# The fetch of the experts' answers is issued by the block behind the experts

## The edit

The semaphores of the ring of answers move into `Answers`, so that they outlive the block of the experts. The waits for the last ten writes and the fetches leave the ends of SyncE's and ScalarE's programs in the expert block, and stand at the start of these engines' programs in the next block. In `linear`, one memset of VectorE moves behind the first chunk's addition.

```diff
 class Answers:
+    NY = 10
     def __init__(self, k, name, space):
...
-        self.sems = self.s_back + [self.s_sum, self.s_x]
+        self.s_out = [sem(f"out{b}") for b in range(self.NY)]
+        self.sems = self.s_back + [self.s_sum, self.s_x] + self.s_out
+
+    def sent_out(self, engine, i):
+        if i >= 0:
+            engine.wait_ge(self.s_out[i % self.NY], 16 * (i // self.NY + 1))

     def fetch(self, engine, j):
         k = self.k
+        for i in range(k.NT - self.NY, k.NT):
+            self.sent_out(engine, i)
         rows_of_all = self.src[j * k.N:(j + 1) * k.N, :].rearrange("(p t) d -> p t d", t=k.T)
         for c in range(k.C):
             engine.dma_start(self.back[:, c, j], rows_of_all[:, c * CT:(c + 1) * CT, :]).then_inc(self.s_back[c], 16)
...
 def experts(...):                 # sync
-                for i in range(NT - NY, NT):
-                    sent_out(sp, i)
-                given.fetch(sp, 0)
...                                # scalar
-                for i in range(NT - NY, NT):
-                    sent_out(act, i)
-                given.fetch(act, 1)
...
 def linear(k, r, taken):
             @block.sync
             def _(sp):
+                taken.fetch(sp, 0)
...
             @block.scalar
             def _(act):
+                taken.fetch(act, 1)
...
             @block.vector
-                v.memset(rows[:, :, P:P + 1], 1.0)
                 for c in range(C):
                     taken.onto_x(dve, c)
+                    if c == 0:
+                        v.memset(rows[:, :, P:P + 1], 1.0)
...
 def softmax_mixer(...):           # sync and scalar
+            if taken:
+                taken.fetch(sp, 0)
...
+            if taken:
+                taken.fetch(act, 1)
```

More of the change, by code:

```diff
@@ L1445, in experts @@
     NT = k.NT
-    NB, NY, NH, LEAD = 12, 10, 3, 4
+    NB, NY, NH, LEAD = 12, given.NY, 3, 4
     slots, answers = k.slots[name], given.src
@@ L1480, in experts @@
         s_ld = [sem(f"load{b}") for b in range(NB)]
-        s_out = [sem(f"out{b}") for b in range(NY)]
+        s_out, sent_out = given.s_out, given.sent_out
         s_tx, s_xT, s_wc, s_g, s_h1, s_hT, s_y, s_yw = (
@@ L1490, in loaded @@
             engine.wait_ge(s_ld[i % NB], 16 * (i // NB + 1))
-        def sent_out(engine, i):
-            if i >= 0:
-                engine.wait_ge(s_out[i % NY], 16 * (i // NY + 1))
         def values(engine, row, i, m, top_value):
```

## What the kernel has to compute

```python
gate = softmax(xf @ gate_w + gate_b)              # layer 0; layer 1 has no bias and silu(x@wg)*(x@wu)
topv, topi = top_k(gate, 2)
combine = (one_hot(topi, 8) * (topv / topv.sum(-1))[..., None]).sum(1)
for e in range(8):
    h = relu(xf @ w1[e] + b1[e])
    acc = acc + (h @ w2[e] + b2[e]) * combine[:, e, None]
x = x + acc                                        # then layer norm and the next layer's mixer:
x = x + linear_attention(layernorm(x))             # behind layer 0's experts
x = x + softmax_attention_with_decay(layernorm(x)) # behind layer 1's experts
```

## Where the time went without the edit

| what | us |
|---|---|
| kernel, median of 3 (lowest, highest) | 1301.67 (1301.02, 1302.93) |
| the profiled execution: its time / its span | 1299.63 / 1297.9 |
| VectorE busy, GpSimd busy in the span | 850.0, 608.6 |

### Its profile

One profiled execution on the slowest core, in us unless ns is written; L12 is line 12 of the kernel. 1 busy time (PEld: TensorE's weight loads), 2 busy tenths in 40 slices (PEclk: granted clock), 3 DMA queues, 4 the chain that ended last, 5 costly groups with the idle time before them and its releaser, 6 DMA issues. The chain is left out here.

```text
span 1297.9 us, 25543 instructions
## 1 busy us (share of the span) xinstructions
PE 1076.5 (83%) x8297; PEld 705.9 (54%) x8306; DVE 850.0 (65%) x2811; ACT 697.4 (54%) x1333; POOL 608.6 (47%) x918
## 2 busy tenths in 40 slices
PE   7877777779499463999469999869968999899998
PEld 3222332326499352999446777624436777644544
DVE  6699999996677456676487777445567777730201
ACT  4786656645155321333158888648847887532311
POOL 4489889881764536754346555010217665100000
PEclk9799999999699775899779999979979999999999
DMA  2999000012157301311200000023420000000000
GB/s 65 188 186 186 1 1 1 1 65 82 52 148 203 92 1 60 77 50 44 82 1 3 3 2 3 2 60 97 164 94 2 3 3 3 2 1 1 17 0 17
DMA packets 89154, 66.80 MB, mean 51 GB/s; under 512 B 15438, under 2 KB 74844, under 8 KB 89020
## 3 DMA queue, kind: packets, MB, share of 16 engines
q1 hardware_dynamic: 83324, 53.65, 18.9%
q0 software_dynamic: 4544, 9.38, 2.1%
q10 hardware_dynamic: 1152, 2.10, 0.4%
HBM read 36.52 MB, written 28.59 MB: 50 GB/s over the span
## 5 line engine op out<-in xcount | busy, mean ns | idle before, releaser
L797 PE MATMUL bank<-moe_weights,ident 128*128 128x512 f32 x256 | 129.2, 628 | 46.4 <-POOL moe_weights L1092 44.4
L1092 POOL TENSOR_TENSOR moe_weights<-moe_weights 128x1024 f32<-128x1024 f32 x64 | 150.7, 2355 | 35.4 <-DVE moe_weights L986 34.7
L986 DVE TENSOR_TENSOR_SCAN moe_weights<-bank,state,dBx 128x512 f32<-128x512 f32 x128 | 157.3, 1271 | 2.2
L2746 DVE CUSTOM_DVE_ANT_0 decay_below<-bank,decay_q_mask 128x256 bf16<-128x256 f32 x256 | 96.4, 421 | 37.5 <-PE bank L2551 36.8
L1547 POOL DMA_INDIRECT moe_answers<-moe_yw,moe_xg x78 | 83.0, 1064 | 75.9 <-DVE moe_yw L1737 41.0
L2746 DVE CUSTOM_DVE_ANT_0 window_below<-bank,window_q_mask 128x192 bf16<-128x192 f32 x256 | 80.1, 354 | 38.5 <-PE bank L2551 37.2
L797 PEld LDWEIGHTS bank<-moe_weights,ident 128*128 128x128 f32 x256 | 45.2, 193 | 104.5 <-POOL moe_weights L1092 67.4
L2683 ACT ACTIVATE moe_back<-bank 128x512 f32<-128x512 f32 x128 | 76.3, 598 | 33.6 <-PE bank L2566 33.0
L897 ACT ACTIVATE bank<-moe_weights,A 128x512 f32<-128x512 f32 x128 | 83.2, 683 | 19.0 <-DVE moe_weights L986 17.4
L1633 PE MATMUL bank<-moe_xgT,moe_wac 128*128 128x128 f32 x624 | 86.0, 283 | 0.0
L1648 PE MATMUL bank<-moe_weights,moe_hT 128*128 x624 | 81.9, 275 | 0.0
(11 more groups left out here) (496 smaller groups left out, 2774.1 us busy)
## 6 DMA issues: line engine op xcount, KB each, us to landing
moe_slots<-blank SPq DMA_DIRECT2D x16, 1040.0 KB, 17.9
deep_rows<-token_weights SPq DMA_DIRECT2D x32, 256.0 KB, 3.8
moe_xg<-moe_slots SPq DMA_DIRECT2D x78, 65.0 KB, 2.0
moe_weights<-in_moe_w SPq DMA_DIRECT2D x16, 256.0 KB
moe_weights<-in_moe_w SPq DMA_DIRECT2D x1, 2048.0 KB, 8.7
moe_weights<-in_moe_wu SPq DMA_DIRECT2D x8, 256.0 KB
moe_back<-moe_answers SPq DMA_DIRECT2D x8, 256.0 KB, 5.3
moe_back<-moe_answers ACTq DMA_DIRECT2D x8, 256.0 KB, 6.1
```

What stands on the lines that cost most here:

```text
L797: last = nc.tensor.matmul(sum_bank(hh)[:], k.ident[:], hC[:, u % 2, hh, :], start=(n == 0), stop=(n == NS - 1))
L986: v.tensor_tensor_scan(h[:, u % 2, hh, :], decay_bank(u, hh)[:], dBx[:, u % 2, hh, :], state[:, n, hh:hh + 1], ALU.mult, ALU.add).then_inc ...
L1092: g.tensor_tensor(hC[:, u % 2], h[:, u % 2], Cs[:, u % 2, None, :].to_broadcast([P, H, CW]), ALU.mult).then_inc(q_hC, 1)
L2746: last = nc.vector.tensor_tensor_reduce(out=below[:, 2 * g + j, :], in0=bank[g % 2][:, j * HW:(j + 1) * HW], in1=q_mask[:], scale=-1.0, sc ...
```

## A guess before measuring

The prediction took the way from the last scattered answer to the next block's first sum as the bound. Exposed fetches of +3.7 and +4.7 us, together +8.4 us, gave 1310.1 us, range 1306.5 to 1312.5.

## On the chip

New time over old: 1.0066, so slower.

The kernel after took 1310.09 us (median of 10 runs, 1307.42 to 1312.19) against 1300.64 us (median of 10, 1298.87 to 1306.04): ratio 1.0066, 95% interval 1.0051 to 1.008. It is slower by 6.6 to 10.4 us.

What follows compares the result with a forecast made beforehand.

Steps and rivals of the forecast that it cites:

- GpSimd's drain, not the waits for the last writes, sets the release: First block's end: SyncE and ScalarE free at 439.5 us, GpSimd's drain ends at 441.95; most of 3.1 us saved is slack.
- The drain is long by the number of scatters, not by the fetches' traffic: At block ends, GpSimd's drain takes about 0.08 us per scatter since the drain before, so the drains should stay.
- The fetch is exposed: Behind each expert block, the fetch starts only at the release, delaying the first sum: +3.7 us first, +4.7 us second.
- Later chunks land ahead of their turn: In the blocks behind the experts, later chunks land before the normalisation chain needs them: nothing added, nothing won back.
- The strongest way to the other side: At both block ends, fetch traffic stretches the drain: release about 4 us earlier, time about 1301.3 us; no separate chance given.

## Looking back

### Why the prediction was right

**The cause of the slowdown.** The change made the kernel 9.45 us slower (1300.64 to 1310.09 us) because the fetch of the answers used to fly under the meeting of the engines at the block's end, and now starts when that meeting is over, while the meeting itself comes no earlier. With the first two of the four chunks fetched in the expert block again, and the other two left in the next block, the kernel took 1300.54 us (ratio 0.9997, interval 0.9987 to 1.0006): the whole loss was the exposed landing of the first two chunks.

**GpSimd's drain, not the waits for the last writes, sets the release: right.** The prediction said that SyncE and ScalarE stood ready at 439.5 us, that GpSimd's drain ended only at 441.95 us, and that most of the 3.1 us taken off their road was slack. After the change the release came 8.1 and 8.4 us behind the start of the last scatter, as before (8.2 and 8.4). With three drains of GpSimd added in its loop over the tiles, in the kernel before, its last drain was short and the two queues were last: the release came 6.0 us behind the start of the last scatter.

**The drain is long by the number of scatters, not by the fetches' traffic: right here, with a limit, and on one reading that does not hold.** The prediction drew 0.08 us for every indirect DMA since the last drain from three drains. Two of them give it (5.6 us for 67, 5.9 us for 71). The third does not: the drain with 4 scatters behind it ended 0.5 us after GpSimd's last work, which is 0.125 us each, and that work was not a scatter; from the end of the last scatter (329.57 us) it was 1.6 us. That drain is a case of the limit below. In the kernel after, with no fetch in flight, they took 8562 and 7772 ns, against 8552 and 7767 ns. A drain added where no scatter was in flight took 2346 ns for 28 scatters and 2674 ns for 32, 84 ns each, and cut the last one from 5.6 and 5.9 us after the last scatter's end to 3.3 and 3.2 us. The limit: with 13 behind it a drain took 1.8 to 3.6 us from the last scatter's end instead of 1.1, the longer ones while other DMAs ran. Of drains, the Trainium skill's VectorE: DVE Perf Modes, section The DRAIN you can't avoid, says that those put in by the runtime are constant, about 12 ns, on all five engines. The drains of this kernel's meetings are the program's own: at the second meeting SyncE's and ScalarE's took 7 to 14 ns, a like size, but GpSimd's at the block's end took 8552 and 7767 ns.

**The fetch is exposed: right; the landing was sized too small, and a gain was left out.** The prediction added +3.7 us at the first boundary and +4.7 at the second. Up to the first sum they were +4.3 and +5.2: the first chunk took 4.4 and 4.8 us to land instead of the 3.9 and 4.5 read from before, and on ScalarE's queue 0.4 us passed from the release to the issue instead of 0.3. At the first boundary, 1.0 us came back where the prediction said that nothing would: of VectorE's first addition onto x and GpSimd's second sum of answers, which overlap, the addition used to start second and took 1.74 us; now it starts first and takes 0.69 us. That leaves +3.3 and +5.1 us, 8.4 together, as the predicted sum; that it came out to the tenth is luck, as the terms' errors cancelled. So is the hit on the time itself, 1310.09 us for 1310.1: the kernel before took 1300.64 us in ten runs, 1.0 us less than the 1301.67 that the forecast started from, and the change cost 9.45 us, 1.0 more than the 8.4. The traces do not show that last 1.0 us at the boundaries, and its cause is open. With the change behind the first expert block alone the kernel took 1303.89 us, +2.7 us on the kernel beside it.

**Later chunks land ahead of their turn: right for the last two, not for the second at the first boundary.** With the last two of the four chunks fetched behind the release, both boundaries were 26.8 and 15.8 us long, as in the kernel before. The second chunk landed at about 450.2 us, when GpSimd, at 450.15 us, was ready for it. VectorE, which had the normalisation of the first chunk to do, did not wait for it, and the 1.0 us that came back there may hang on this lateness: the times fit it, and no run tests it alone.

**The strongest way to the other side** was, in the prediction's words, that the fetch traffic does stretch the drain, so that moving them would bring the release forward. They did not: without the fetches the drains kept their length to 10 ns.

### What to carry to other kernels

Before taking a wait off an engine's road to a meeting of all engines, look up who arrives last, in the drains' own rows: they are not counted as busy and show in no group. If another engine is last, the wait was free, and a transfer that was issued ahead of the meeting had its latency hidden for nothing; issue ahead of it at least the pieces that the next block wants first. Where GpSimd issues many indirect DMAs, look at its next drain too: here it paid for them there again.

### What the runs showed of the hardware

GpSimd's drain cost 84 ns for each indirect DMA since its last one, with all of them landed (28: 2346 ns, 32: 2674 ns), and the same rate fits the drains with 39, 67 and 71 behind them (3.3, 5.6 and 5.9 us after the last scatter's end). With 13 or fewer it does not: those ended 1.6 to 3.6 us after it. One more drain ahead of the loop over the tiles was free in the second expert block and not in the first: there GpSimd was behind with its scatters, and the last one came 3.0 us later.

Of a sum of GpSimd and an addition of VectorE, both of 128x512 in f32, the one that started second took 1.74 us in both kernels (the addition, at 445.41 us behind the sum at 445.38 us; the sum, at 450.26 us behind the addition at 450.19 us); where they did not overlap they took 1.25 and 0.69 us.

The last indirect DMA of the first expert block, a whole tile of answers, landed 2.2 us after its start. The Trainium skill's DMA: Bandwidth & Descriptors, section Anatomy of one DMA — SWDGE (gpsimd) path, gives about 2.0 us of fixed cost for a DMA from GpSimd, most of it the receipt of the write. The trace agrees with the size, 2.2 us with the data in it; how it divides, no run here shows.

The spans of the two profiled executions differ by 11.2 us, 2.8 more than the boundaries. 0.7 us of it lies in the mixer (198.5 and 199.1 us from its first turn on TensorE to the reduction of VectorE that stands behind its last work) and 1.9 us in the layers behind it: from that reduction to the end it was 450.8 us before and 452.7 after, but also 450.9 us in the kernel with the change in the first block only, 452.4 in the kernel before with three drains added in each loop, and 452.8 in the kernel with two chunks fetched early, which lost nothing. So it does not follow the change. Two windows of the kernel before, and the same stretch of the kernel after (window, its length, busy us and instructions of each engine, TensorE's granted clock, DMA share, GB/s):

```profile
850.00:860.00 10.00, 4.01 (x10) 2.10 (x10) 8.62 (x49) 1.66 (x3) 4.17 (x4) 0.50 0.80 190
860.00:862.00 2.00, 1.73 (x7) 0.90 (x8) 1.01 (x4) 0.78 (x2) 0.58 (x2) 0.93 0.06 17
```

```profile
859.30:869.30 10.00, 4.01 (x10) 2.10 (x10) 8.60 (x49) 1.65 (x3) 4.17 (x4) 0.50 0.79 187
869.30:871.30 2.00, 1.71 (x2) 0.73 (x3) 1.02 (x4) 0.23 (x1) 0.58 (x2) 0.50 0.11 33
```

The same work stands ahead of both, at the lower clock of 1.2 GHz (0.50 of 2.4). In one execution the clock rose within the next 2 us (0.93), in the other it was still at 0.50, and a pair of matmuls of 128x512 took 2.07 us for 1.13. The time of one execution can so move by some 2 us without the change having a part in it; effects of that size have to be read from medians of many runs or from the boundaries themselves.
